# Eight-block MoE and Mamba kernel: result rows sent by per-buffer semaphores, additions of the last group but one placed behind the experts, ranks of the order set anew

**Profile.** The page is one execution under the profiler, slowest core; times in us unless marked ns, Lnnn a source line. Parts: engine busy times, 40 slices in busy tenths (PEclk is TensorE's granted clock), DMA queues, the critical chain, the costliest instruction groups (busy, mean ns, idle before and its releaser), DMA issues.

```text
span 915.6 us, 16102 instructions
## 1 busy us (share of the span) xinstructions
PE 838.3 (92%) x4924; PEld 637.2 (70%) x4924; DVE 633.4 (69%) x2152; ACT 514.6 (56%) x1047; POOL 503.2 (55%) x589
## 2 busy tenths in 40 slices
PE   7999899999999999999989999989899998989981
PEld 7668586758578587676767677856777776577761
DVE  5397678896766866888568956779665568834452
ACT  3877657757877558367655535634564455314430
POOL 3169363768344388764654456268333627667553
PEclk8999899999999999899999999999999999989996
DMA  9600000001011012111122123111122321122332
GB/s 296 273 1 1 0 1 1 2 18 39 14 37 35 27 38 64 41 47 36 50 84 73 42 89 99 30 41 46 53 84 89 108 60 47 59 76 85 91 120 95
DMA packets 66245, 57.10 MB, mean 62 GB/s; under 512 B 7739, under 2 KB 59195, under 8 KB 65947
## 3 DMA queue, kind: packets, MB, share of 16 engines
q1 hardware_dynamic: 57235, 37.65, 13.5%
q0 software_dynamic: 8640, 17.74, 6.3%
q10 hardware_dynamic: 288, 0.67, 0.3%
HBM read 27.39 MB, written 28.65 MB: 61 GB/s over the span
## 4 chain that ended last, share of the span: by engine, by line
PE 43%; POOL 19%; issue 13%; DVE 12%; DMA 8%; ACT 5%; SPq 0%; POOLq 0%; DVEq 0%; ACTq 0%
PE psum L803 9%; PE psum L534 8%; PE psum L823 6%; POOL sorted_x L1752 5%; POOL c_y L1780 4%; POOL sent_y L1795 2%; POOL sorted_l L1752 2%; PE psum L614 2%; DMA sorted_x<-g_xn,r_slot 1%; PE psum L529 1%; DMA sent_y<-e_y,l_to 1%; PE psum L738 1%; DMA e_sx<-sorted_x 1%; PE psum L743 1%; PE psum L573 1%
## 5 line engine op out<-in xcount | busy, mean ns | idle before, releaser
L1752 POOL DMA_INDIRECT sorted_x<-g_xn,r_slot x96 | 96.1, 1001 | 83.0 <-DVE r_slot L1237 47.0
L1780 POOL DMA_INDIRECT c_y<-sorted_y,r_slot x96 | 93.4, 973 | 69.3 <-DMA sorted_y<-e_y 31.8
L803 PE MATMUL psum<-gu_w,e_sx 128*128 x368 | 127.7, 477 | 1.2 <-ACT e_sx L1409 0.7
L823 PEld LDWEIGHTS psum<-d_w,e_h 88*128 88x128 f32 x736 | 91.2, 193 | 14.8 <-issue 11.7
L823 PE MATMUL psum<-d_w,e_h 88*128 x736 | 99.1, 279 | 2.3 <-ACT e_h L1409 1.5
L1258 DVE TENSOR_TENSOR e_h<-e_h,psum 128x352 f32<-128x352 f32 x96 | 47.8, 502 | 64.6 <-ACT e_h L1588 64.4
L803 PEld LDWEIGHTS psum<-gu_w,e_sx 128*128 128x128 f32 x368 | 66.8, 197 | 34.9 <-issue 14.9
L1588 ACT ACTIVATE e_h<-psum 128x352 f32<-128x352 f32 x96 | 42.9, 451 | 83.4 <-PE psum L803 83.0
L1409 ACT ACTIVATE e_h<-psum 88x512 f32<-88x512 f32 x96 | 54.6, 573 | 52.2 <-PE psum L534 51.3
L529 PE MATMUL psum<-ones 128*128 128x128 f32 x520 | 73.0, 283 | 3.5 <-POOL ones L1819 1.9
L529 PEld LDWEIGHTS psum<-ones 128*128 128x128 f32 x520 | 67.2, 199 | 8.9 <-issue 3.4
(11 more groups left out here) (246 smaller groups left out, 2069.7 us busy)
## 6 DMA issues: line engine op xcount, KB each, us to landing
e_sx<-sorted_x SPq DMA_DIRECT2D x66, 128.0 KB, 2.2
sorted_y<-e_y SPq DMA_DIRECT2D x66, 128.0 KB, 1.8
m_cv<-sorted_l SPq DMA_DIRECT2D x22, 130.0 KB, 2.3
xs<-in_x SPq DMA_DIRECT2D x8, 256.0 KB, 6.7
sorted_x<-c_y SPq DMA_DIRECT2D x4, 512.0 KB, 14.0
sorted_l<-c_y SPq DMA_DIRECT2D x4, 512.0 KB, 16.9
c_y<-sent_y SPq DMA_DIRECT2D x8, 256.0 KB, 3.6
out<-xs SPq DMA_DIRECT2D x7, 256.0 KB, 2.5
```

What stands on the lines that cost most here:

```text
L803: last = e.matmul(two.banks[j].tile[:, 0:2 * IEXP], e_xT[k % 4][:, j * P:(j + 1) * P], gu_w[:, bass.ds(which[j] * (2 * IEXP), 2 * IEXP)], ...
L823: last = e.matmul(bank.tile[:, j * P:(j + 1) * P], e_hT[s][0:IHALF, (2 * j + c) * P:(2 * j + c + 1) * P], d_w[:, bass.ds(which[j] * (2 * D ...
L1752: e.indirect_dma_start(out=sorted_x[n] if g < LAST else sorted_l[g - LAST], out_offset=bass.IndirectOffsetOnAxis(ap=r_slot[n][:, k, t:t + ...
L1780: e.indirect_dma_start(out=c_y[i % 2][:, k, j, :], out_offset=None, in_=sorted_y[n], in_offset=bass.IndirectOffsetOnAxis(ap=r_slot[n][:, k ...
```

**Timings so far.**

| | us |
|---|---|
| median of 3 runs | 906.46 (906.28 to 907.28) |
| the profiled execution | 916.95 |
| its span, first to last instruction | 915.6 |
| busy in the span: PE | 838.3 |
| DVE | 633.4 |
| ACT | 514.6 |
| POOL | 503.2 |

**Task.**

```
scores   = softmax(xn @ gate_w.T)                  # 8 experts
w        = scores * in_top2                        # two experts for each token
h        = silu(g) * u, (g, u) = xn @ gate_up[e]   # 128 -> 2 x 176
out      = sum over the two experts of w_e * (h @ down[e])
out     += sigmoid(xn @ shared_gate) * shared_ffn(xn)
x        = x + 0.5 * out
```

**Patch.** The sends of groups 6 and 7 count on four semaphores, `sent0` to `sent3`, one for each buffer `e_y`; POOL's wait for earlier fours of sends is gone. `stored(k)` asks for exactly the sends of pair k - 4 (new function `sent`), and `sent_rows` waits for all four semaphores. The rank of the sends is 72.0 behind their pair for group 6 and 10.0 for group 7 (13.0 for both before). The additions of group 6 on DVE are taken up by the order only when the last `e_y` of group 7 is there (`given`). The constants of the ranks become lists with an entry for each block or group, of which a few have new values: TAP_STEP, GATED_AT[6], COMBINED_AT[1], KV_AT[2], [5] and [7], SECOND_AT[3] and [5], GATED_AGAIN_AT[7].

```diff
--- before.py
+++ after.py
@@ -84,36 +84,35 @@
 
 
 
-STEP = 25.1
-MAMBA_AT = 16.3
-CHUNK_AT = 29.3
+FIRST = [0.0, 25.1, 50.2, 75.3, 100.4, 125.5, 150.6, 175.7]
+MAMBA = [16.3, 41.4, 66.5, 91.6, 116.7, 141.8, 166.9, 192.0]
+CHUNK_AT = [29.3, 29.3, 29.3, 29.3, 29.3, 29.3, 29.3, 29.3]
 GAP = 4.91
-TAP_STEP = 0.94
+TAP_STEP = 0.98
 FOLD_AT = 37.6
-FINISH_AT = 12.7
-AGAIN = 3.26
-GATED_AT = 25.2
-SORTED_AT = 7.0
-PAIR_AT = 23.9
+FINISH_AT = [12.7, 12.7, 12.7, 12.7, 12.7, 12.7, 12.7, 12.7]
+AGAIN = [3.26, 3.26, 3.26, 3.26, 3.26, 3.26, 3.26, 3.26]
+GATED_AT = [25.2, 25.2, 25.2, 25.2, 25.2, 25.2, 24.2, 25.2]
+SORTED_AT = [7.0, 7.0, 7.0, 7.0, 7.0, 7.0, 7.0, 7.0]
+PAIR_AT = [23.9, 23.9, 23.9, 23.9, 23.9, 23.9, 23.9, 23.9]
 PACE = 3.12
-COMBINED_AT = 19.3
-KV_AT = 145.8
-SECOND_AT = [161.0, 194.0, 193.0, 266.0, 411.0, 456.0, 575.0, 545.0]
-GATED_AGAIN_AT = 47.0
-FIRST = [STEP * b for b in range(NBLK)]
-MAMBA = [t + MAMBA_AT for t in FIRST]
+COMBINED_AT = [19.3, 22.3, 19.3, 19.3, 19.3, 19.3, 19.3, 19.3]
+KV_AT = [145.8, 145.8, 133.8, 145.8, 145.8, 142.8, 145.8, 170.8]
+SECOND_AT = [161.0, 194.0, 193.0, 265.0, 411.0, 459.0, 575.0, 545.0]
+GATED_AGAIN_AT = [47.0, 47.0, 47.0, 47.0, 47.0, 47.0, 47.0, 53.0]
 
 TAPPED_BY = [sum(len(TAPPED[k // BLK_PER_BATCH]) for k in range(b)) for b in range(NBLK + 1)]
 FOLDED_BY = [XBC_CHUNKS * b - n for b, n in enumerate(TAPPED_BY)]
-CHUNK = [[t + CHUNK_AT + GAP * j for j in T4] for t in MAMBA]
-FINISH = [t[3] + FINISH_AT for t in CHUNK]
-FFN0 = sorted([(FIRST[b], 0, b) for b in range(NBLK)] + [(FINISH[b] + AGAIN, 1, b) for b in range(NBLK)])
-SECOND = [FIRST[7] + t for t in SECOND_AT]
-GATED = [t + GATED_AT for t in FINISH] + [t + GATED_AGAIN_AT for t in SECOND]
-SORTED = [GATED[GB * g + GB - 1] + SORTED_AT for g in range(ROUNDS * NGROUP)]
-PAIR = [[SORTED[g] + PAIR_AT + PACE * k for k in range(PAIRS)] for g in range(ROUNDS * NGROUP)]
-COMBINED = [PAIR[i // GB][-1] + COMBINED_AT + 10.0 * (i % GB) for i in range(ROUNDS * NBLK)]
-KV = [COMBINED[b] + KV_AT for b in range(4)] + [max(COMBINED[b] + KV_AT, SECOND[b - 4] + 16.0) for b in range(4, NBLK)]
+CHUNK = [[t + at + GAP * j for j in T4] for t, at in zip(MAMBA, CHUNK_AT)]
+FINISH = [t[3] + at for t, at in zip(CHUNK, FINISH_AT)]
+FFN0 = sorted([(FIRST[b], 0, b) for b in range(NBLK)] + [(FINISH[b] + AGAIN[b], 1, b) for b in range(NBLK)])
+SECOND = [175.7 + t for t in SECOND_AT]
+GATED = [t + at for t, at in zip(FINISH + SECOND, GATED_AT + GATED_AGAIN_AT)]
+SORTED = [GATED[GB * g + GB - 1] + SORTED_AT[g] for g in range(ROUNDS * NGROUP)]
+SEND_AT = [72.0, 10.0]
+PAIR = [[SORTED[g] + PAIR_AT[g] + PACE * k for k in range(PAIRS)] for g in range(ROUNDS * NGROUP)]
+COMBINED = [PAIR[i // GB][-1] + COMBINED_AT[i // GB] + 10.0 * (i % GB) for i in range(ROUNDS * NBLK)]
+KV = [COMBINED[b] + KV_AT[b] for b in range(4)] + [max(COMBINED[b] + KV_AT[b], SECOND[b - 4] + 16.0) for b in range(4, NBLK)]
 FFN0_AT = {(again, b): i for i, (_, again, b) in enumerate(FFN0)}
 
 SEMAPHORES = """
@@ -124,7 +123,7 @@
 m_state m_stateq m_y m_gated m_sq m_rrms m_gturn m_gT m_out m_res
 g_var g_rstd g_shift g_xn g_turn g_xT g_logits g_sub g_sgexp g_exp g_any g_weight s_gate s_up s_silu s_h s_down s_res
 r_before r_rank r_free r_slot r_expert zero0 zero1 scatter0 scatter1
-sx0 sx1 sx2 sx3 e_tr e_xT e_gu e_silu e_h e_trh e_hT e_down e_y sy0 sy1 sy2 sy3 sent_to sent0 sent1 added gather0 gather1 c_add store
+sx0 sx1 sx2 sx3 e_tr e_xT e_gu e_silu e_h e_trh e_hT e_down e_y sy0 sy1 sy2 sy3 sent_to sent0 sent1 sent2 sent3 added gather0 gather1 c_add store
 k_var k_rstd k_shift k_xn k_turn k_xT k_qkv k_bias k_sub k_exp k_k k_q k_ctx k_ctxsum k_cm
 o_turn o_qT o_bias o_num o_div o_addq o_turn2 o_oT o_proj o_res
 dve pool
@@ -488,9 +487,12 @@
 
         def stored(k):
 
-
-            n, t = divmod(k - 4 - LAST * PAIRS, PAIRS)
-            return (f"sy{k % 4}", 16 * (k // 4)) if n < 0 else (f"sent{n}", 16 * min(4 * (t // 2 + 1), MAXT))
+            return (f"sy{k % 4}", 16 * (k // 4)) if k - 4 < LAST * PAIRS else (f"sent{k % 4}", sent(k % 4, k - 3))
+
+        def sent(s, k):
+
+
+            return 16 * sum(pair_tiles(x % PAIRS) for x in range(LAST * PAIRS, k) if x % 4 == s)
 
         def zero_loads(n):
 
@@ -1292,7 +1294,9 @@
                     landed = gathered(i, half)
                     if g >= LAST:
                         y = y.rearrange("p k j c -> p (k j c)").rearrange("p (j k c) -> p k j c", k=TOPK, c=DM)
-                    yield T + 8.0 + 2.0 * tiles[0], 1.2, ("s_res", i + 1), landed
+
+                    given = ROUNDS * NGROUP * PAIRS if g == LAST else 0
+                    yield T + 8.0 + 2.0 * tiles[0], 1.2, ("s_res", i + 1), landed, ("e_y", given)
                     on.wait_ge("s_res", i + 1)
                     on.wait_ge(*landed)
                     for k in range(TOPK):
@@ -1786,15 +1790,12 @@
             def send(n, t):
                 k = (LAST + n) * PAIRS + t
                 for j in range(pair_tiles(t)):
-
-                    moved = moved_by(0, min(2 * t + j, MAXT - (n == NLAST - 1) * (MAXT % UNDER_WAY + 1)))
-                    yield PAIR[LAST + n][t] + 13.0, 1.25, ("e_y", k + 1), ("sent_to", n * PAIRS + t + 1), (f"sent{n}", moved)
+                    yield PAIR[LAST + n][t] + SEND_AT[n], 1.25, ("e_y", k + 1), ("sent_to", n * PAIRS + t + 1)
                     on.wait_ge("e_y", k + 1)
                     on.wait_ge("sent_to", n * PAIRS + t + 1)
-                    on.wait_ge(f"sent{n}", moved)
                     e.indirect_dma_start(
                         out=sent_y[n], out_offset=bass.IndirectOffsetOnAxis(ap=l_to[n][:, 2 * t + j:2 * t + j + 1], axis=0),
-                        in_=e_y[k % 4][:, j, :], in_offset=None).then_inc(*S.up(f"sent{n}", 16, ROWS))
+                        in_=e_y[k % 4][:, j, :], in_offset=None).then_inc(*S.up(f"sent{k % 4}", 16, ROWS))
                 yield None
 
             def attn_kv(b):
@@ -1920,8 +1921,13 @@
             def sent_rows(i, t0, m):
 
                 n, j0 = i // GB - LAST, i % GB * TILES_PER_BLOCK + t0
-                yield COMBINED[i] + 4.0 + t0, 0.0, (f"sent{n}", 16 * MAXT), ("c_add", i - 1)
-                on.wait_ge(f"sent{n}", 16 * MAXT)
+                k = (LAST + n + 1) * PAIRS
+                yield (COMBINED[i] + 4.0 + t0, 0.0, ("sent0", sent(0, k)), ("sent1", sent(1, k)), ("sent2", sent(2, k)),
+                       ("sent3", sent(3, k)), ("c_add", i - 1))
+                on.wait_ge("sent0", sent(0, k))
+                on.wait_ge("sent1", sent(1, k))
+                on.wait_ge("sent2", sent(2, k))
+                on.wait_ge("sent3", sent(3, k))
                 on.wait_ge("c_add", i - 1)
                 y = c_y[i % 2][:, :, :, :].rearrange("p k j c -> p (k j c)").rearrange("p (j r) -> p j r", j=TILES_PER_BLOCK)
                 landed = gathered(i, t0 // 2)[0]
```

**Effect.** Change in run time: -1.2%.

The changed kernel took 900.11 us (898.60 to 900.87, 4 runs) against 906.87 us (906.28 to 908.32, 4 runs) for the kernel before. The ratio is 0.9884, 95% interval 0.9852 to 0.9916; it is not the quotient of these two medians, which is 0.9925.

What follows compares the result with a forecast made beforehand. POOL's pauses and the experts bound the end: with the last e_y 2.5 us earlier and no pauses, the last send lands at 900.0 instead of 906.21 us; 6.2 us off the 906.46 us median gives 900.3 us, range 893 to 907 us.

Steps and rivals of the forecast that it cites:

- The pauses: POOL's waits after every four sends: without the four late ones 8.76 us go and POOL stops being the bound.
- The additions: Group 6's 16 DVE additions, moved behind the last e_y: experts end 2.5 us earlier, bounds 1.6 and 5.3 us.
- the split of the hole: The 5.32 us hole in the experts on PE: 1.6 us surely gained from the additions, the rest crowding of loads.
- the crowding of loads: Four loads of sent rows, 1 MB, ahead of sorted rows in SP's queue; this part of the hole can stay.
- The ranks: New order of sends and other steps: no price of their own, counted 0.
- the sends' rank: Group 6's sends ranked among group 7's scatters on POOL, both 1.27 us each; counted 0.
- the other new values: Eight other new rank constants, counted 0; up to 4 us gained if group 5's gathers end sooner, a loss possible.
- Hole closed and the gathers end sooner: Rival: the hole in the experts closes wholly and POOL's gathers end sooner; 894.5 us, chance 0.16.
- The waits come back as another: Rival: POOL's sends wait for e_y and l_to each time with a 0.77 us restart; 904.9 us, chance 0.11.
- The cover is missing: Rival: DVE still has group 6's additions to do when the last rows arrive; 906.1 us, no change, chance 0.08.
- The slower one: Rival: block 7's later keys delay a_cm 21.7 us and the scatters behind it 9.9 us; 910.2 us, chance 0.13.
- The tail: From the last send's landing to the span's end: fixed 9.4 us stay; stores beside the last loads at most 1 us.

Runs made afterwards that it cites:

- e7_old_order: Kernel before, instruction order kept on all engines, only POOL's waits for fours of sends removed (four semaphores, exact buffer wait); ratio 0.9959 to the kernel before.
- e0_before: Kernel before, unedited, executed once more for a second trace; 910.77 us.
- e8_no_given: Changed kernel without the clause that puts group 6's additions behind the last e_y; ratio 0.9950 to the kernel before.
- e2_adds_last: Kernel before with only group 6's additions moved behind the last e_y, POOL's waits and ranks kept; ratio 1.0017 to the kernel before.
- e9_after: Changed kernel again, unedited, in a second measurement; ratio 0.9905 to the kernel before.
- e6_pause_back: Changed kernel, order kept, with POOL's waits for fours of sends put back, exact buffer wait kept; ratio 0.9973 to the kernel before.
- e5_send13: Changed kernel with the sends ranked 13 behind their pair again instead of 72 and 10; ratio 1.0043 to the kernel before.
- e1_no_pause: Changed kernel with old constants, sends at 13 and no moved additions, so only the waits gone, planned anew; ratio 1.0088 to the kernel before.
- e3_both: Kernel before with waits removed and group 6's additions moved, all ranks old, planned anew; ratio 1.0090 to the kernel before.
- e4_ranks: Kernel before with only the new constants, sends still at 13, pauses and additions as before; ratio 0.9944 to the kernel before.
- e11_kv_old: Changed kernel with KV_AT back at 145.8 for all blocks; ratio 1.0089 to the kernel before.

**Why the time was right and part of the working was not.**

**The pauses** were right in their mechanism. The forecast gave them 3.7 us at the end (last send 2.54 us behind the last e_y's end instead of 6.24 us); with the order held fixed the chip gave 3.7 us (e7_old_order). That the two agree so well says little: the interval is 1 to 6.5 us, 6.24 us is a reading of one trace, and from e0_before to e7_old_order the distance fell by 2.6 us, 5.1 to 2.5 us. In the changed kernel it is 1.5 us, as in its new order the copy of the last e_y, one tile, comes by itself behind the one before it. Landing times did not grow.

**The additions** were taken at 2.5 us, in bounds of 1.6 to 5.3 us. In the changed kernel they are worth 4.1 us (e8_no_given). The mis-sized step is the split of the hole, "I take 2.5 us, nearer to the lower". With the pauses still there, moving the additions alone brought the last e_y 3.2 us forward (e2_adds_last), and in the changed kernel 4.4 us (e8_no_given to e9_after). That the crowding of loads can stay was right: PE still waits 1.15 us for sorted rows in e9_after and 2.94 us in e6_pause_back, with no additions in DVE's queue, though not at all in the first trace of the changed kernel. In the kernel before the edit is worth nothing (e2_adds_last), since POOL's pauses then set the end: the additions pay only once the pauses are gone.

**The ranks** are where the working failed: both parts of them, the sends' rank and the other new values (nine, not eight), were counted as 0, and both were wrong. The sends' rank, 72 for group 6, was taken as an exchange of equal POOL work. But who goes first decides when the last scatter of group 7 ends, and group 7's experts hang on all 16 scatters. At 13 the last scatter comes 14 us later and PE runs dry (e5_send13). In the kernel before, the first and the last of the 32 scatters are 62.9 us apart (e0_before, 778.82 to 841.74 us), in the changed kernel 63.8 us, in e5_send13 77.6 us. Planned anew without pauses and at the old rank they are 80.3 and 77.2 us apart and the kernel is 0.9% slower (e1_no_pause, e3_both). So the pauses had kept the scatters in time; the likely way, argued from how `weave` chooses and not traced in it, is that in its model POOL was free while a send had to wait, and scatters got in. The 12.6 us between e5_send13 and the changed kernel are what SEND_AT takes back; they are not a gain over before, but the price that the edit would have had, and the forecast saw neither side of it.

The other new values gain 5.1 us (e4_ranks), also counted 0, with a bound of 4 us. That bound lay in the wrong place: it was the time between group 6's slots and its first scatter, which stays at 4.2 us, while the slots themselves come earlier.

**Why the total fits all the same.** Pauses 3.7 and additions 2.5 us gave 6.2 us, all of it in the tail. Measured were 6.8 us (medians, first measurement), 8.6 us (0.95%, second) or 10.5 us (1.16%, first ratio). By the ratios the new constants alone bring 0.56% (e4_ranks) and the rest of the change brings the 0.39% that e9_after has more, 3.5 us, between 0 and some 7 us by the intervals; by the traces the tail gave 4.9 to 5.7 us and upstream 5.1 us. So by these numbers the tail gave a little less than the forecast said, and about as much came from a term that it had at 0. Single effects of 3.7, 4.1 and 5.1 us would add up to 12.9 us; that is more than was measured, but with intervals of some 3 us on each the runs don't settle whether they add. That the medians hit the forecast to 0.2 us is luck; that the time lies in the range is only in part the working's merit.

**The rivals.** "Hole closed and the gathers end sooner" had its first half right in one trace of two, and its second in effect only: the first scatter came 5 us earlier, but with the slots and not by shorter gathers behind them. "The waits come back as another" fell: POOL's waits for e_y stand beside working experts, and the last send starts 1.5 us behind the last e_y. "The cover is missing" fell: DVE waited 1.89 us for the last rows after group 6's additions. The slower one, that KV_AT[7] delays a_cm and so everything behind, fell: a_cm comes earlier than in the kernel before (710.89 against 715.28 us in e0_before), not 21.7 us later. Against the old list the new one does delay a_cm, by 5 to 7 us, yet with the old list the kernel is 1.8% slower (e11_kv_old). The measure should have been group 7's slots, not group 6's.

**The tail** after the last landing was 9.9 us, not 9.4 us, within the 1 us allowed for the stores: in SP's queue a store stands between the loads of sent rows (888.44 us), and the last load takes 3.92 us.

**The share of the additions in the last sends**: of two sends beside the additions the one at 885.11 us took 1.07 us, like the 1.08 us of the earlier trace rows, and the one at 883.84 us took 0.97 us as ever. The rule of the Trainium skill, page "SBUF — State Buffer", on the shared port pair, of a wait until the other instruction is finished, would have given up to 0.30 us each; the trace shows 0.10 us once.

**What to carry to other kernels.**

When a wait is removed from a kernel whose order is planned, measure it twice: with the old order held fixed, and planned anew. Here the first gave 0.4% and the second, at the old ranks, cost 0.9%: the new plan let the last scatters wait, and it seems that the wait had been what let them through. Where two kinds of work share a queue, ask which of them starts an engine that would otherwise run dry, and let that one pass, even ahead of work that is ready; equal durations don't make an exchange free. And where a pause on one kind of transfer was dear, look for the same pause on the others: the scatters' was worth another 0.7%, or 0.2 to 1.2% by the intervals. Where constants of a plan change too, set distances from a landmark beside the total: they tell a gain upstream from one in the tail.

**What the runs showed of the hardware.**

Indirect DMAs of 64 KB, issued every 1.27 us without waiting for one another, landed after 2.2 to 2.3 us in the median, without pauses as with them (single ones took up to 4.8 us without, 4.5 us with them). At that pace, with the median landing, two at most are under way at once in either kernel, so the runs don't say what more of them would cost. After a wait for a landing the next one started 0.77 us behind it (874.28 to 875.05 us before), where 0.30 us lie between two that wait for nothing. The unedited kernel's own first scatter of group 6 fell at 778.8 and 782.0 us in two executions, and kernels with the same instructions up to there gave 774.5 to 781.8 us: a landmark this deep in a kernel is only good to some 4 us from one trace.
